# The order of two blocks of TensorE work in every step of the edge passes

## The chip, the cores and the metric

One core of one Trainium2 chip. The time is device microseconds (us) of one execution of the whole program. The kernel before takes 6910.53 us, the median of three runs (6904.11 to 6912.34).

## The reference

A graph with 3125 nodes and 103125 edges, 64 features per node. Four blocks follow each other; each adds its result to the node features and normalises them:

```python
x = layernorm(x + gat_twice(x, edges))              # passes gat1, gat2
x = layernorm(x + transformer_conv_twice(x, edges)) # passes tc1, tc2
x = layernorm(x + point_transformer(x, edges))      # pass pt
x = layernorm(x + light_gcn_twice(x, edges))        # gc1, gc2, as matrix products
```

The first five passes are softmax sums over the edges that end in one node: a logit for each edge (from the source's row, the target's row and, in tc and pt, the edge's own features), a maximum for each target, `w = exp(logit - max)`, and then `sum(w * value) / sum(w)`. The point transformer needs a small network on each edge's coordinates (two layers, each normalised and put through a GELU).

## The kernel before

Edges are sorted by target and cut into two streams that are worked on side by side in partitions 0 to 63 and 64 to 127. Each pass has G = 102 groups; a group is 2 x 512 edges. In a group, edges lie along the free axis, so a softmax over one target's edges is a scan along it.

In step c of a pass the engines work on different groups at once:

- GpSimd (`pass_pool`, L647) fetches the source rows of a group with eight indirect DMAs, up to three groups ahead (three buffers, `U = 3`). SyncE (`pass_sp`) loads the indices, flags, target rows and edge features, and in tc and pt stores count tiles (L586).
- TensorE (`pass_pe`) turns the gathered rows of group c+1 (`turn_sources`: logits part into bank `pS`, values part into `pV`; lines L665, L670, L672), turns the target rows of group c+2 (`turn_targets`, L681) and turns the results back, in two halves that share the one bank `pN` (`turn_back`, L717, L718, L720, L721): the second half of group c-2 and the first half of group c-1. In tc it also makes the scores (L700), in tc and pt two products that count edges by node (`count_product`, L564).
- ScalarE (`pass_act`) in step c first copies the second half of group c-2 out of `pN` and starts its two stores (`evacuate`, L910, L916), then makes the weights of group c (`exponentiate`, L893 to L900), then copies the first half of group c-1.
- VectorE (`pass_dve`) in step c combines logits (L808), spreads the targets (L797), weighs the values of group c-1 (`weigh`, L858), takes the running maximum (L831), the denominators (L866) and numerators (L872) of group c-1, and in tc and pt adds the counts (L575).

In the two gat passes every engine also does a share of the point transformer's small network, in a rhythm of three steps (`mlp_step_pe`, `mlp_step_act`, `mlp_step_dve`): ScalarE does its large share, three GELUs and a root with their table loads, at the end of each step whose number is a multiple of 3 (L387, L345, L322, L326, L349); TensorE multiplies (L314), sums squares (L336), spreads the roots (L370) and turns them (L355, in every third step, ahead of the turned-back half); VectorE scales (L377).

Nothing plans the order: each engine runs its instructions in the order in which the functions write them, and semaphores hold an engine until what it reads is there or what it overwrites is used. The waits that bear on the two blocks are these. `turn_sources(c+1)` waits for the gathered rows of group c+1, for `combined` of group c (L808 of step c) and, before its second half, for `weighed` of group c-1. `turn_back(c-2, 1)` waits for the sums of group c-2 and for `evacuated` of the first half of the same group, since both halves use `pN`. `evacuate(c-2, 1)` waits for `turn_back(c-2, 1)`.

Of the kernel before, what the change touches and what calls it, by code (L numbers as in the profile page):

```python
# [85 lines left out]
def build(nc, a):  # L86
# [15 lines left out]
    def sem(name):  # L102
        if name not in sems:
            sems[name] = ctx.enter_context(nc.semaphore(name))
        return sems[name]

    def need(eng, name, value):

        if not isinstance(value, int) or value > 0:
            eng.wait_ge(sem(name), value)  # L110

    with ctx:
# [171 lines left out]
        def batch_before(kind, it, i):  # L284

            return BATCHES * order(kind) + B // U * it + i
# [64 lines left out]
        def batch_turn(pe, kind, it, i):  # L351
            n = batch_before(kind, it, i)
            pe.wait_ge(sem("mlp_rooted"), n + 1)
            need(pe, "mlp_roots_kept", n)
            pe.transpose(rootT, root[:, :], ident).then_inc(sem("mlp_roots_turned"), 1)  # L355
# [57 lines left out]
        def mlp_step_pe(pe, kind, it, c, place):  # L413

            if place == 1 and c > 0 and mlp_here(it, c - 1):
                mlp_variance(pe, kind, it, c - 1)
            if spread_at(it, c, place) is not None:
                mlp_spread(pe, kind, it, spread_at(it, c, place), last_layer(it, c - 1))
            if place == 1 and mlp_here(it, c):
                if c > 2 * U - 1:  # L420
                    m = last_layer(it, c - 5 if c % U == 1 else c - 4)
                    pe.wait_ge(sem("mlp_scaled"), mlp_done(kind, it, m))
                mlp_product(pe, kind, it, c)
# [73 lines left out]
        def count(kind, it, c):  # L497
            return base(kind) + B * it + c + 1

        def lap(it, c):  # L500

            return B // U * it + c // U

        def head(kind):

            return 3 * B if kind in MLP_IN else B
# [5 lines left out]
        def nload(kind):  # L512
            return 4 if kind.startswith("gat") else 5

        def loads_before(kind):

            return 16 * (G // U) * sum(nload(k) for k in KINDS[:order(kind)])
# [5 lines left out]
        def walk(eng, step, head=B):  # L523

            for c in range(head):
                step(0, c, c == 0, False)
            with eng.Fori(0, (G - B - head) // B) as it:
                for c in range(head, head + B):
                    step(it, c, False, False)
            for c in range(G - B, G):  # L530
                step(0, c, False, c == G - 1)
# [24 lines left out]
        def count_product(pe, kind, it, c, k):  # L556

            if not started(kind, it, c, k):
                return
            m, r = slot(kind, it, c, k), (2 * c + k) % 2  # L560
            pe.wait_ge(sem("window_hots"), m + 1)
            need(pe, "window_added", m)
            for h in range(2):
                last = pe.matmul(pC[:, 0:COLS], low[r][:, h, :], high[r][:, h, :], start=h == 0, stop=h == 1)  # L564
            last.then_inc(sem("window_products"), 1)
# [89 lines left out]
        def pass_pe(pe, kind):  # L655
            gat = kind.startswith("gat")
            edge = None if gat else ident if kind == "pt" else we[int(kind == "tc2")]
            ek = 128 if kind == "pt" else 64

            VS = 2  # L660

            def turn(out, s, half, signal):

                if edge is not None:
                    pe.matmul(out[:, :], edge[0:ek, :], ea[s][0:ek, :], start=True, stop=False)  # L665
                for j in range(J):
                    rows = Gt[s][:, j, :, :].rearrange("p c f -> p (c f)")[:, half:256:2]
                    cols = out[:, T * j:T * j + T]
                    if edge is None:
                        last = pe.transpose(cols, rows, ident)  # L670
                    else:
                        last = pe.matmul(cols, rows, ident, start=False, stop=(j == J - 1))  # L672
                last.then_inc(sem(signal), 1)

            def turn_targets(it, c):
                s = c % U
                n = count(kind, it, c)
                pe.wait_ge(sem(f"loaded{s}"), loads_before(kind) + 16 * nload(kind) * (lap(it, c) + 1))
                need(pe, "spread_out", n - 1)
                for j in range(J):  # L680
                    last = pe.transpose(pX[:, T * j:T * j + T],  # L681
                                        xd[s][:, j, :, :].rearrange("p c f -> p (c f)"), ident)
                last.then_inc(sem("targets_turned"), 1)

            def turn_sources(it, c):
                s = c % U
                n = count(kind, it, c)
                pe.wait_ge(sem(f"{kind}_gathered{s}"), 2 * J * 16 * (lap(it, c) + 1))
                need(pe, "combined", n - 1)
                turn(pS, s, 0, "logits_turned")  # L690
                need(pe, "weighed", n - VS)
                turn(pV[c % VS], s, 1, "values_turned")

            def score(it, c):

                s = c % U
                n = count(kind, it, c)
                pe.wait_ge(sem("combined"), n)
                need(pe, "differences", n - 1)
                pe.matmul(pR[:, :], bones8[:, :], sr[:, :], start=True, stop=True).then_inc(sem("scored"), 1)  # L700

            def turn_back(it, c, k):

                s = c % U
                n = count(kind, it, c)
                pe.wait_ge(sem("denominated"), n)
                pe.wait_ge(sem("numerated"), n)
                if gat:
                    pe.wait_ge(sem("topped"), n)
                need(pe, "evacuated", 2 * n - 2 + k)  # L710
                out = pN[:, :].rearrange("p (j c h f) -> p j c h f", j=2, c=2, h=2)
                for i in range(2):
                    j = 2 * k + i
                    part = den[s][:, T * j:T * j + T]
                    if gat:

                        pe.matmul(out[:, i, :, 1, :], part, even, start=True, stop=False)  # L717
                        pe.matmul(out[:, i, :, 1, :], M[s][:, T * j:T * j + T], odd, start=False, stop=True)  # L718
                    else:
                        pe.transpose(out[:, i, :, 1, :], part, ident)  # L720
                    last = pe.transpose(out[:, i, :, 0, :], num[s][:, T * j:T * j + T], ident)  # L721
                last.then_inc(sem("turned_back"), 1)

            def step(it, c, first, last):
                if kind in ("tc1", "tc2"):
                    score(it, c)
                if gat and c % U == 2 and c > U:
                    batch_turn(pe, kind, it, c // U - 1)
                if not (isinstance(it, int) and B * it + c < 2):
                    turn_back(it, c - 2, 1)  # L730
                if not last:
                    turn_sources(it, c + 1)
                if kind in COUNTED:
                    count_product(pe, kind, it, c, -1)
                if c + 2 < G:
                    turn_targets(it, c + 2)
                if gat:
                    mlp_step_pe(pe, kind, it, c, 0)
                if not first:
                    turn_back(it, c - 1, 0)  # L740
                if gat:
                    mlp_step_pe(pe, kind, it, c, 1)
                if kind in COUNTED:
                    count_product(pe, kind, it, c, 0)

            turn_targets(0, 0)
            turn_sources(0, 0)
            turn_targets(0, 1)
            walk(pe, step, head(kind))
            turn_back(0, G - 2, 1)  # L750
            turn_back(0, G - 1, 0)
            turn_back(0, G - 1, 1)
            if gat:
                mlp_tail_pe(pe, kind)
# [999 lines left out]
```

## Time and profile before

| | us |
|---|---|
| median of three runs | 6910.53 |
| the profiled execution | 6895.42 |
| its span, first to last instruction | 6893.6 |
| PE busy | 4878.8 (71%) |
| DVE busy | 4982.3 (72%) |
| ACT busy | 2629.2 (38%) |
| POOL busy | 4326.5 (63%) |
| gat1, first to last step | 182 to 1423 |
| gat2 | 1605 to 2840 |
| tc1 | 3068 to 4100 |
| tc2 | 4222 to 5272 |
| pt | 5436 to 6492 |

PE is TensorE's matmul queue, PEld its weight loads, DVE VectorE, ACT ScalarE, POOL GpSimd, SP SyncE; a q after a name is the engine's instruction sequencer. A busy share over the whole span mixes five passes with different limits, so the stretches are read one by one.

### The profile page before, as it was taken

What the parts mean: (1) busy time and instruction counts of PE and PEld (TensorE: products, weight loads), DVE (VectorE), ACT (ScalarE), POOL (GpSimd) and SP (SyncE); (2) the same over time, 40 slices, a digit from 0 to 9 for tenths busy, and PEclk for the clock granted to TensorE, in tenths of its full rate; (3) what the DMA queues carried; (4) which work ended last, traced back from release to release, by engine and by line L of the source; (5) the groups of instructions that cost most, each with busy time, mean ns of one, the idle gap of its engine ahead of it and who ended that gap; (6) DMA issues with size and microseconds to landing.
All of it is one profiled execution on the core that took longest, in us unless ns stands there. A gap on an engine that the chain in (4) does not pass through costs nothing. (4 is left out here: it accounts for less than half of the span.)

```text
span 6893.6 us, 102859 instructions
## 1 busy us (share of the span) xinstructions
PE 4878.8 (71%) x23586; PEld 3560.0 (52%) x23586; DVE 4982.3 (72%) x8422; ACT 2629.2 (38%) x4400; POOL 4326.5 (63%) x4380
## 2 busy tenths in 40 slices
PE   1687787855777878637777765777775677777588
PEld 1566666644666666524444443444443445545355
DVE  5666766655667666559999985989987599989711
ACT  0455555543555555423333332333332233333200
POOL 3776666637766666447777757777775577777500
PEclk9676766656777666659999987999997688888799
DMA  5555555525555555327776755667764577767666
GB/s 210 137 141 140 134 136 138 138 66 121 142 139 134 137 137 138 96 64 182 180 181 180 180 146 125 180 173 180 179 173 116 122 189 190 189 185 189 171 220 214
DMA packets 1543547, 1067.59 MB, mean 155 GB/s; under 512 B 746802, under 2 KB 1360184, under 8 KB 1543344
## 3 DMA queue, kind: packets, MB, share of 16 engines
q1 hardware_dynamic: 846236, 486.00, 26.0%
q0 software_dynamic: 140192, 282.81, 17.3%
q10 hardware_dynamic: 556916, 296.64, 14.6%
q8 instruction: 58, 0.95, 0.1%
q14 instruction: 145, 1.19, 0.1%
HBM read 686.65 MB, written 463.12 MB: 167 GB/s over the span
## 5 line engine op out<-in xcount | busy, mean ns | idle before, releaser
L647 POOL DMA_INDIRECT rows<-table,ix x4080 | 4038.1, 990 | 1602.0 <-issue 1225.6
L720 PE MATMUL ps<-cst,den 128*128 128x128 f32 x1224 | 383.1, 332 | 833.1 <-DVE num L872 739.7
L893 ACT ACTIVATE arg<-dl 128x512 f32<-128x512 f32 x510 | 321.4, 630 | 1562.5 <-DVE dl L838 1058.8
L910 ACT ACTIVATE rows<-ps 128x512 f32<-128x512 f32 x1020 | 606.6, 595 | 799.3 <-PE ps L721 795.3
L672 PEld LDWEIGHTS ps<-cst,rows 128*128 128x128 f32 x4896 | 666.6, 203 | 453.2 <-issue 453.2
L797 DVE TENSOR_TENSOR_SCAN ex<-fl,ex,ps 128x512 f32<-128x512 bf16 x510 | 647.0, 1269 | 221.9 <-PE ps L681 221.8
L717 PE MATMUL ps<-cst,den 128*128 128x128 f32 x1632 | 467.1, 381 | 436.5 <-ACT rows L910 297.8
L720 PEld LDWEIGHTS ps<-cst,den 128*128 128x128 f32 x1224 | 196.2, 160 | 1046.8 <-issue 921.1
L672 PE MATMUL ps<-cst,rows 128*128 128x128 f32 x4896 | 735.3, 295 | 0.0
L717 PEld LDWEIGHTS ps<-cst,den 128*128 128x128 f32 x1632 | 362.2, 270 | 619.0 <-issue 352.1
L721 PE MATMUL ps<-cst,num 128*128 128x128 f32 x2040 | 657.4, 334 | 0.0
L872 DVE TENSOR_TENSOR_SCAN num<-ps,num,pv 128x512 f32<-128x512 f32 x510 | 649.1, 1273 | 0.0
L866 DVE TENSOR_TENSOR_SCAN den<-ps,den,wt 128x512 f32<-128x512 f32 x510 | 639.4, 1254 | 0.0
L575 DVE SCALAR_TENSOR_TENSOR M<-M,same,ps 128x400 f32<-128x400 f32 x610 | 382.6, 627 | 272.6 <-PE ps L564 230.9
L900 ACT ACTIVATE ps<-arg 128x512 f32<-128x512 f32 x510 | 304.3, 597 | 561.2 <-DVE num L872 561.1
L858 DVE TENSOR_TENSOR pv<-wt,ps 128x512 f32<-128x512 f32 x510 | 340.8, 668 | 196.8 <-ACT ps L900 196.5
L377 DVE TENSOR_TENSOR scratch<-scratch,ps 128x512 f32<-128x512 f32 x204 | 140.3, 688 | 458.6 <-PE ps L370 449.5
L665 PE MATMUL ps<-ea,we 64*128 64x512 f32 x816 | 465.6, 651 | 0.0
L681 PE MATMUL ps<-cst,xd 128*128 128x128 f32 x2040 | 333.9, 290 | 166.4 <-DMA ea<-in_ea 67.1
L718 PE MATMUL ps<-cst,M 128*128 128x128 f32 x1632 | 431.4, 358 | 0.0
L831 DVE TENSOR_TENSOR_SCAN Nx<-ps,Nx,fl 128x512 f32<-128x512 f32 x306 | 388.9, 1271 | 0.1
L721 PEld LDWEIGHTS ps<-cst,num 128*128 128x128 f32 x2040 | 360.4, 177 | 43.2 <-issue 31.2
(276 smaller groups left out, 9096.1 us busy)
## 6 DMA issues: line engine op xcount, KB each, us to landing
ends<-rows ACTq DMA_DIRECT2D x1020, 256.0 KB
fl<-flags SPq DMA_DIRECT2D x1020, 128.0 KB
xd<-spread SPq DMA_DIRECT2D x1020, 128.0 KB
counts<-M SPq DMA_DIRECT2D x610, 200.0 KB
rows<-table,ix POOLq DMA_INDIRECT x4080
TT<-counts SPq DMA_DIRECT2D x12, 3200.0 KB, 11.1
rows<-counts SPq DMA_DIRECT2D x12, 3200.0 KB, 11.2
spread<-arg SPq DMA_DIRECT2D x51, 512.0 KB, 10.7
```

Source lines behind the costliest of these rows:

```text
L647: pool.indirect_dma_start(out=Gt[s][:, j, h, :], out_offset=None, in_=table[:, :], in_offset=on_axis0(ix[s][:, k:k + 1])) \
L665: pe.matmul(out[:, :], edge[0:ek, :], ea[s][0:ek, :], start=True, stop=False)
L672: last = pe.matmul(cols, rows, ident, start=False, stop=(j == J - 1))
L717: pe.matmul(out[:, i, :, 1, :], part, even, start=True, stop=False)
L718: pe.matmul(out[:, i, :, 1, :], M[s][:, T * j:T * j + T], odd, start=False, stop=True)
L720: pe.transpose(out[:, i, :, 1, :], part, ident)
L721: last = pe.transpose(out[:, i, :, 0, :], num[s][:, T * j:T * j + T], ident)
L797: dve.tensor_tensor_scan(ex[s][:, :], fl[s][:, 0:W], pX[:, :], ex[s - 1][:, W - 1:W], ALU.mult, ALU.add).then_inc(sem("spread_out"), 1)
L831: dve.tensor_tensor_scan(Nx[s][:, 1:W + 1], logit[:, :], fl[s][:, W:2 * W], Nx[s - 1][:, W:W + 1], ALU.max, ALU.add).then_inc(sem("maxima" ...
L866: dve.tensor_tensor_scan(den[s][:, :], decay[:, :], wt[:, :], den[s - 1][:, W - 1:W], ALU.mult, ALU.add).then_inc(sem("denominated"), 1)
L872: dve.tensor_tensor_scan(num[s][:, :], decay[:, :], pv[:, :], num[s - 1][:, W - 1:W], ALU.mult, ALU.add).then_inc(sem("numerated"), 1)
L910: act.activation(O[s][:, :, 2 * k:2 * k + 2, :], pN[:, :].rearrange("p (j c f) -> p c j f", j=2, c=2), ACT.Copy) \
```

## The change

In `step` of `pass_pe`, the block that turns the gathered rows of group c+1 now comes before the block that turns back the second half of group c-2. Both blocks, their waits and everything else stay as they are.

```diff
@@ -726,10 +726,10 @@
                     score(it, c)
                 if gat and c % U == 2 and c > U:
                     batch_turn(pe, kind, it, c // U - 1)
+                if not last:
+                    turn_sources(it, c + 1)
                 if not (isinstance(it, int) and B * it + c < 2):
                     turn_back(it, c - 2, 1)
-                if not last:
-                    turn_sources(it, c + 1)
                 if kind in COUNTED:
                     count_product(pe, kind, it, c, -1)
                 if c + 2 < G:
```

## Rows read from the trace of the kernel before

**Rows 1.** Stretches gat1, tc1, pt: length, busy PE, PEld, DVE, ACT, POOL, clock, DMA

```profile
182.00:1423.00 1241.00, 977.18 (x4933) 828.00 (x4931) 858.36 (x1133) 676.28 (x1047) 836.20 (x800) 0.69 0.51 136
...
3068.00:4100.00 1032.00, 769.43 (x3828) 481.49 (x3827) 951.97 (x1813) 359.36 (x602) 760.95 (x797) 0.98 0.70 178
...
5436.00:6492.00 1056.00, 764.85 (x3628) 526.57 (x3626) 950.71 (x1816) 359.47 (x603) 757.92 (x797) 0.83 0.71 187
```

**Rows 2.** Waits in gat1: who waited for whom, us in total, times, longest

```profile
PE ps L717 <- ACT rows L910: 140.1, 32, 4.9
```

**Rows 3.** Timeline of gat1: start, us, engine, line, tiles, count, idle before and releaser

```profile
923.61 0.69 DVE L838 TENSOR_TENSOR dl<-sl,Nx 128x512 f32<-128x512 f32 x1
...
925.32 1.33 PE L670 MATMUL ps<-cst,rows 128*128 128x128 f32 x8
925.56 0.60 ACT L910 ACTIVATE rows<-ps 128x512 f32<-128x512 f32 x1 [0.78 <-PE ps L721]
...
926.49 0.60 PE L681 MATMUL ps<-cst,xd 128*128 128x128 f32 x4
...
927.39 0.63 ACT L893 ACTIVATE arg<-dl 128x512 f32<-128x512 f32 x1 [1.23 <-issue]
...
929.63 0.58 ACT L910 ACTIVATE rows<-ps 128x512 f32<-128x512 f32 x1
...
938.02 0.58 ACT L910 ACTIVATE rows<-ps 128x512 f32<-128x512 f32 x1
...
938.66 0.80 PE L717 MATMUL ps<-cst,den 128*128 128x128 f32 x2 [4.64 <-ACT rows L910]
...
949.20 0.69 DVE L377 TENSOR_TENSOR scratch<-scratch,ps 128x512 f32<-128x512 f32 x1 [1.09 <-PE ps L370]
```

**Rows 4.** Two stretches of one cycle in gat1, columns as in group 1

```profile
927.39:938.60 11.21, 6.63 (x50) 5.49 (x48) 10.39 (x14) 11.05 (x16) 7.38 (x8) 0.89 0.53 140
938.66:960.73 22.07, 19.15 (x89) 15.75 (x90) 14.85 (x21) 8.99 (x15) 14.05 (x14) 0.65 0.47 131
```

**Rows 5.** Timeline of gat1 five cycles later, columns as in group 3

```profile
1112.03 1.79 PE L670 MATMUL ps<-cst,rows 128*128 128x128 f32 x8
...
1113.66 0.60 PE L681 MATMUL ps<-cst,xd 128*128 128x128 f32 x4
...
1116.69 0.60 ACT L910 ACTIVATE rows<-ps 128x512 f32<-128x512 f32 x1 [0.31 <-PE ps L721]
```

**Rows 6.** Timeline of one step of tc1

```profile
3508.67 1.02 PE L700 MATMUL ps<-sr,bones 128*128 128x512 f32 x2
...
3509.53 0.27 PE L720 MATMUL ps<-cst,den 128*128 128x128 f32 x1
...
3510.06 0.29 PEld L665 LDWEIGHTS ps<-ea,we 64*128 64x128 f32 x2 [0.17 <-issue]
...
3514.35 0.50 PE L564 MATMUL ps<-sl,low 128*128 128x400 f16 x2
...
3514.78 0.63 ACT L893 ACTIVATE arg<-dl 128x512 f32<-128x512 f32 x1 [4.02 <-DVE dl L838]
...
3517.72 0.60 ACT L900 ACTIVATE ps<-arg 128x512 f32<-128x512 f32 x1 [1.12 <-DVE num L872]
...
3519.37 0.66 DVE L858 TENSOR_TENSOR pv<-wt,ps 128x512 f32<-128x512 f32 x1
```

**Rows 7.** Timeline of one step of pt

```profile
5809.49 0.50 PE L564 MATMUL ps<-dc,low 128*128 128x400 f16 x2
...
5810.34 0.47 PE L720 MATMUL ps<-cst,den 128*128 128x128 f32 x1 [0.35 <-ACT rows L910]
```

**Rows 8.** Waits in pt, columns as in group 2

```profile
DVE M L575 <- PE ps L564: 77.3, 82, 2.8
...
PE ps L720 <- ACT rows L910: 10.6, 31, 0.4
```

**Rows 9.** Lines of POOL in pt: shapes, count, busy, mean ns, idle before, releasers

```profile
L647 POOL DMA_INDIRECT rows<-table,ix x797 | 758.2, 951 | 282.8 <-issue 236.0 <-DMA ix<-in_src_g 44.4 <-PE ps L672 2.4
```

## The prediction, made before the changed kernel ran

> **What bounds the kernel now.** I read the stretches of the passes first [rows 1], because the chain that ended last covers only the tail of the program. In tc1 and pt VectorE is busy 952 of 1032 us and 951 of 1056 us: about 9.3 us of each 10.1 to 10.4 us step. In gat1 nobody is: VectorE 858 and TensorE 977 of 1241 us. So tc and pt run close to one engine's own work, and gat runs round a loop of waits that has to be found. gat2, within a few us of gat1, and tc2, like tc1, are read from the same rows.
>
> In gat1 the waits [rows 2] show TensorE idle 32 times, 4.4 us each, for ScalarE's copy L910: once in three steps. The timeline shows the loop [rows 3, 4]. Call A the step whose number is a multiple of 3, B and C the two after it. In step A TensorE turns back the second half of group c-2; ScalarE has waited for just that (L910 at 925.56, idle 0.78). Then ScalarE goes without a pause: the stores, the weights (L893 at 927.39), the other half (L910 at 929.63), the small network's share, and at 938.02 the copy L910 for which TensorE has been idle 4.64 us (L717 at 938.66). It is busy 11.05 of the 11.21 us up to there [rows 4]. From 938.66 on the loop is TensorE's: busy 19.15 of 22.07 us, at a granted clock of 0.65, with VectorE's scaling waiting for it (L377, 1.09 idle) and its two short idles answered by VectorE; at 960.73 the next step A's half has been turned back. One turn of this loop is three steps, (1112.03 - 925.32) / 5 = 37.3 us [rows 3, 5]. It has no slack but the one named below.
>
> **The change, gat.** It removes and adds no instruction; eight transposes (L670) go ahead of the turned-back half. Everything behind the pair on TensorE starts when it did: the sum of the two blocks is the same. What moves is the end of the half, later by the length of the L670 block, from L670 to the next line L681.
>
> In step A that end releases ScalarE, so the loop is longer by the block: 926.49 - 925.32 = 1.17 us in the cycle shown [rows 3]. Does anything absorb it? L893 could use VectorE's differences from 924.30 on (L838, 923.61 + 0.69), so it is held by the copy and its stores alone. After the weights ScalarE copies the first half of group c-1, and for that it sometimes waits for TensorE: not at all at 929.63, but 0.31 us in the cycle at 1112, where the block is 1113.66 - 1112.03 = 1.63 [rows 5]. That wait is slack: TensorE's end of this half does not move. So the first costs 1.17 - 0 and the last 1.63 - 0.31 = 1.32. The pattern repeats every six cycles; the six, worked out alike, are 1.17, 0.88, 1.14, 0.54, 1.01, 1.32, mean 1.01. From step 12 to step 99 each gat pass has 30 steps A, so 60 x 1.01 = 61 us. The bounds are the least of the six and a block of 1.71 (four of them have it) with no slack: 0.54 x 60 = 32 and 1.71 x 60 = 103.
>
> In step C the same delay falls on a copy after which ScalarE waits for VectorE anyway, and in step B the copy (938.02) follows other work of ScalarE without idle: nothing. The first eleven steps of a pass wait for gathered rows; there the half now stands behind that wait. I take 0, since the gathers set the pace there.
>
> **The change, tc.** Here the order puts the half behind `turn_sources`, ahead of the count product L564, for which VectorE waits. The half no longer waits for the first half's copy out of the shared bank; but that wait cost the matmuls nothing: L700's two passes fill the time and L720 follows at 3509.53 without idle [rows 6]. So L564 stays where it is. The one unknown is the seam: a weight load of `turn_sources` comes 0.17 late after short transposes (L665, 3510.06). Behind L700 this may vanish, behind L672 another may appear. Bounds 0.17 x 204 steps = 35 us either way; I take 0, because the seam moves and does not go.
>
> ScalarE must hide the later copy. The half now ends about when L564 starts, 3514.35, the copy begins there, and L893 follows 1.83 later (as 925.56 to 927.39 in [rows 3]): 3516.2 in place of 3514.78, 1.4 late. L900 has waited 1.12 for VectorE, so it is 0.3 late and ends at 3518.6; L858 needs it at 3519.37. 0.7 us of cover is left. Without it each 0.1 us over would cost 306 x 0.1 = 31 us in tc and pt.
>
> **The change, pt.** There is no score between the count product and the half, and TensorE does idle: L564 ends at 5809.99, L720 starts at 5810.34, 0.35 after [rows 7]. `turn_sources` can fill that (its logits are free, VectorE's first instruction of the step being done). VectorE waits for the second count product in 82 steps, 77.3 us [rows 8], so what TensorE saves VectorE saves. TensorE's idle is recorded 31 times, 10.6 us [rows 8]; in the other 51 waiting steps the count product runs at the lower of the two clock levels and covers more; I give them 0.2 each. Sum 10.6 + 10.2 = 21 us saved. Bounds: 0, and 44, since GpSimd works or issues 758.2 + 236.0 of the 1056 us and waits 44.4 for indices [rows 9]; a faster pass would next be late for gathered rows.
>
> A rule of the Trainium skill bears on this (TensorE: Matmul & The Clock Gate, section HAM oscillation): pauses between bursts of matmuls drop the array to half rate, and each burst then starts slow. The rows agree that far: clock 0.98 in tc1 with one pause a step, 0.83 in pt with two [rows 1]. By the rule pt, left with one, would come near tc1's clock and save the whole 44, a net of 17 us less than below. I stay with 21: pt has less matmul work per step than tc1, so the one pause that is left is no shorter.
>
> **Sum.** 61 + 0 - 21 = 40 us. The profiled execution would go from 6895.42 (span 6893.6, 1.8 around it) to 6935; the median of the runs shown is 15 us above that execution, so 6910.5 + 40 = 6950 us.
>
> **The rivals.**
>
> Faster (chance 0.09): TensorE's clock in the loop. The stretch from 938.66 runs at 0.65 [rows 4]. Bringing rows forward, and another spacing of the bursts, may let the higher level (2.4 GHz) come earlier in it. A clock of 0.70 would shorten its 19.15 us by 1.4 a cycle: 61 - 84 - 21 = -44, 6867 us. It decides from 0.7 us a cycle on (40 / 60). For it: the clock alone makes one and the same block last 1.17 or 1.63 us [rows 3, 5]. Against it: what comes between the idle and step A is untouched.
>
> No change (0.18): ScalarE's loop takes up more of the delay than I see, every cycle costing the least of the six (32 us), while pt gains 21 to 44: +11 to -12, about 6911. For it: the waits on either side of each link shift too. Against: the loop's ScalarE part is without gaps [rows 4].
>
> Slower still by the clock (0.07): TensorE's idle of 4.64 grows by the delay, and by the same rule of the skill longer pauses mean more time at half rate. A clock of 0.60 in the stretch costs 1.6 a cycle: 61 + 96 - 21 = 136, 7047 us. Against: after 4.64 us of idle the stretch already begins at the low level.
>
> Slower by a lost cover (0.05): ScalarE's 0.7 us in tc and pt is used up, say by stores that take longer to issue, and 0.3 us more per step reach VectorE: 40 + 306 x 0.3 = 132, 7043 us.
>
> **How the numbers follow.** The forecast has 0.61; its own range, from 32 and 103 in gat narrowed to six-cycle means of 0.75 to 1.3 (45 to 78), pt's 10 to 35 and a third of tc's 35, is 6922 to 6980. The range that should hold 8 in 10 reaches down past most of the no-change case and a little above: 6902 to 6990. This measurement tells about 0.2% (14 us) from no change. Faster takes 0.09 and a thin edge of the no-change case: 0.10. Same takes the rest of that case and the forecast's lower edge: 0.19. Slower: 0.71.
>
> **What would show it.** Right: gat1 and gat2 longer by some 30 us each; in step A, L670 directly behind L314, and the copy L910 later by the block; TensorE's idle for ScalarE's copy longer than 4.64. pt shorter by about 21, its L665 right behind L564, VectorE's wait for L564 smaller; tc unchanged, L858 still without a wait. Wrong: gat stretches of the old length, L858 in tc waiting for L900, L665 or L670 waiting for gathered rows in the middle of a pass, or a granted clock in gat or pt that moved by more than 0.03.

## The result, and the profile after

The changed kernel takes 7089.89 us (median of four runs, 7078.32 to 7100.49) against 6911.43 for the kernel before, run beside it: a ratio of 1.0255, 95% interval 1.0228 to 1.0281. That is 176 us slower, where the prediction said 40, and outside its range (6902 to 6990). The profiled execution took 7100.49, its span 7098.7.

The stretches of gat1, gat2, tc1, tc2 and pt of the changed kernel, with the columns of [rows 1] (length, busy PE, PEld, DVE, ACT, POOL, granted clock, DMA share, GB/s; `x` is a count of instructions):

```profile
183.00:1472.00 1289.00, 1027.92 (x4931) 871.40 (x4930) 858.78 (x1133) 672.38 (x1047) 847.98 (x799) 0.68 0.51 131
1657.00:2946.00 1289.00, 1023.02 (x4932) 867.44 (x4930) 858.34 (x1132) 670.58 (x1045) 846.86 (x802) 0.68 0.51 131
3180.00:4254.00 1074.00, 795.74 (x3828) 487.07 (x3826) 945.49 (x1813) 344.52 (x601) 756.39 (x796) 0.95 0.65 171
4376.00:5459.00 1083.00, 807.14 (x3830) 492.83 (x3828) 947.60 (x1816) 343.81 (x601) 756.23 (x796) 0.94 0.64 170
5624.00:6700.00 1076.00, 747.38 (x3631) 543.50 (x3630) 946.56 (x1816) 349.75 (x603) 757.88 (x797) 0.82 0.67 183
```

Every pass is longer: gat1 by 48 us and gat2 by 54, tc1 by 42 and tc2 by 33, pt by 20. VectorE's busy time is what it was, within 7 us a pass; it waits more in between.

**gat.** One cycle in gat1 of the changed kernel, to be read beside [rows 3] (start, us, engine, line, tiles, count, idle before and its releaser):

```profile
905.94 2.07 PE L314 MATMUL ps<-h1T,wd 7*128 7x512 f32 x2 [0.78 <-DVE scratch L377]
907.93 1.99 PE L670 MATMUL ps<-cst,rows 128*128 128x128 f32 x8
...
909.71 0.64 PE L717 MATMUL ps<-cst,den 128*128 128x128 f32 x2
...
912.09 0.60 ACT L910 ACTIVATE rows<-ps 128x512 f32<-128x512 f32 x1 [2.70 <-PE ps L721]
...
913.90 0.63 ACT L893 ACTIVATE arg<-dl 128x512 f32<-128x512 f32 x1 [1.21 <-issue]
...
924.53 0.58 ACT L910 ACTIVATE rows<-ps 128x512 f32<-128x512 f32 x1
...
925.17 0.79 PE L717 MATMUL ps<-cst,den 128*128 128x128 f32 x2 [5.34 <-ACT rows L910]
```

As forecast, L670 stands directly behind L314 and ahead of the turned-back half, the copy L910 waits for it (2.70 instead of 0.78), the weights L893 follow, and TensorE's idle for the later copy grew from 4.64 to 5.34. The two parts of the loop follow, with the columns of the stretches above. The first line is ScalarE's part, the other two are TensorE's part in two cycles that follow each other, from its restart to the end of step A's half:

```profile
913.90:925.17 11.27, 5.71 (x43) 4.81 (x43) 10.77 (x14) 11.06 (x16) 8.38 (x8) 0.89 0.52 133
925.17:951.02 25.85, 22.95 (x99) 19.47 (x100) 14.90 (x20) 8.99 (x15) 17.35 (x16) 0.59 0.50 136
885.63:912.05 26.42, 23.52 (x98) 20.13 (x99) 14.91 (x20) 8.88 (x15) 17.18 (x17) 0.56 0.50 129
```

Over 52 such cycles of gat1 and gat2, ScalarE's part went from 11.96 to 11.27 us on average, TensorE's from 23.79 to 26.14, and the cycle from 37.62 to 39.27 (1.86 more lies between the two parts, in both kernels).

**tc.** VectorE now waits for stores of count tiles: it writes three buffers in turn, and may not write one whose last store has not landed. Its waits in tc1, as in [rows 8] (us in total, times, longest); before, the second line had 5.8 us in 13 times:

```profile
DVE M L575 <- PE ps L564: 85.8, 75, 5.5
DVE M L575 <- DMA counts<-M: 37.4, 27, 3.4
```

And some steps last 14.7 to 15.9 us instead of 10.1. The timeline of one of them, tc1 of the changed kernel, from the stores of the turned-back rows (L916) on:

```profile
3419.92 1.18 ACTq L916 DMA_DIRECT2D ends<-rows  x2
...
3422.43 2.67 SPq L586 DMA_DIRECT2D counts<-M  x2
...
3424.23 1.12 PE L665 MATMUL ps<-ea,we 64*128 64x512 f32 x2
...
3426.21 0.63 DVE L575 SCALAR_TENSOR_TENSOR M<-M,same,ps 128x400 f32<-128x400 f32 x1 [1.65 <-DMA counts<-M]
...
3433.57 0.32 PE L720 MATMUL ps<-cst,den 128*128 128x128 f32 x1 [3.68 <-DVE num L872]
...
3435.97 2.07 PE L665 MATMUL ps<-ea,we 64*128 64x512 f32 x2
...
3444.70 0.69 PE L564 MATMUL ps<-sl,low 128*128 128x400 f16 x2
...
3445.53 0.63 DVE L575 SCALAR_TENSOR_TENSOR M<-M,same,ps 128x400 f32<-128x400 f32 x1 [5.53 <-PE ps L564]
```

Read it downwards. VectorE waits 1.65 for a count store; its numerators (L872) come later, so TensorE's pause ahead of L720 is 3.68 instead of the usual 2.6; behind that pause TensorE's L665 lasts 2.07 where it lasted 1.12 (the lower of the two clock levels, 1.2 against 2.4 GHz); the count product L564 is late and VectorE loses 5.53. The granted clock is 1.00 in the first of the two L665 rows and 0.50 from the second up to the count product. There were 5 such steps in tc1 and 7 in tc2, each behind a count store wait of 1.1 to 1.8. A pause of that length does not always bring one: of 36 pauses ahead of L720 that lasted over 3 us in tc1 and tc2, 12 were followed by a long step.

In [rows 6] the half had been turned back ahead of L665; now it is behind, so its stores are issued later in the step, 2.5 us ahead of the count stores L586. In the same step of the kernel before they came 6.9 us ahead:

```profile
3510.93 0.94 ACTq L916 DMA_DIRECT2D ends<-rows  x2
...
3515.63 0.47 SPq L621 DMA_DIRECT2D ea<-in_ea  x1
...
3517.84 2.18 SPq L586 DMA_DIRECT2D counts<-M  x2
```

**pt.** The waits in pt, to be read beside [rows 8]; before, the first and third line were 25.0 (26 times) and 2.5 (2 times):

```profile
DVE M L575 <- DMA counts<-M: 69.8, 39, 3.4
DVE M L575 <- PE ps L564: 55.9, 57, 2.4
...
PE ps L665 <- DMA rows<-table,ix: 13.2, 10, 2.4
```

The wait that was to shrink shrank, from 77.3 to 55.9, but the wait for count stores grew by 45, and TensorE met the gathered rows. What the smaller wait is worth is seen with the four buffers below.

### The profile page after: what moved, and what is told of

Same layout as the page of the kernel before. It is cut to its first block and busy times, and to the rows that moved or that the text cites. A ratio compares the mean times of both kernels' runs of the same rounds, so it can differ in the third digit from the quotient of the medians.

```text
span 7098.7 us, 102859 instructions
## 1 busy us (share of the span) xinstructions
PE 5019.0 (71%) x23586; PEld 3679.6 (52%) x23586; DVE 4966.8 (70%) x8422; ACT 2583.7 (36%) x4400; POOL 4340.8 (61%) x4380
## 5 line engine op out<-in xcount | busy, mean ns | idle before, releaser
L910 ACT ACTIVATE rows<-ps 128x512 f32<-128x512 f32 x1020 | 603.3, 592 | 2231.3 <-PE ps L721 2228.6
L720 PE MATMUL ps<-cst,den 128*128 128x128 f32 x1224 | 345.3, 305 | 886.0 <-DVE num L872 871.0
L672 PEld LDWEIGHTS ps<-cst,rows 128*128 128x128 f32 x4896 | 716.8, 216 | 479.2 <-issue 479.2
L672 PE MATMUL ps<-cst,rows 128*128 128x128 f32 x4896 | 788.6, 310 | 0.0
L717 PE MATMUL ps<-cst,den 128*128 128x128 f32 x1632 | 474.8, 387 | 428.1 <-ACT rows L910 292.4
L720 PEld LDWEIGHTS ps<-cst,den 128*128 128x128 f32 x1224 | 185.4, 151 | 962.5 <-issue 962.5
L872 DVE TENSOR_TENSOR_SCAN num<-ps,num,pv 128x512 f32<-128x512 f32 x510 | 649.0, 1273 | 0.0
L893 ACT ACTIVATE arg<-dl 128x512 f32<-128x512 f32 x510 | 321.1, 630 | 892.8 <-issue 529.0
L721 PE MATMUL ps<-cst,num 128*128 128x128 f32 x2040 | 631.6, 323 | 0.0
L858 DVE TENSOR_TENSOR pv<-wt,ps 128x512 f32<-128x512 f32 x510 | 340.4, 667 | 275.6 <-ACT ps L900 275.5
L665 PE MATMUL ps<-ea,we 64*128 64x512 f32 x816 | 487.4, 679 | 0.1
L681 PE MATMUL ps<-cst,xd 128*128 128x128 f32 x2040 | 351.7, 301 | 167.1 <-DMA ea<-in_ea 68.3
L718 PE MATMUL ps<-cst,M 128*128 128x128 f32 x1632 | 448.8, 371 | 0.0
L670 PEld LDWEIGHTS ps<-cst,rows 128*128 128x128 f32 x1632 | 306.9, 221 | 219.8 <-issue 137.5
L670 PE MATMUL ps<-cst,rows 128*128 128x128 f32 x1632 | 364.1, 388 | 59.8 <-DMA rows<-table,ix 53.0
L681 PEld LDWEIGHTS ps<-cst,xd 128*128 128x128 f32 x2040 | 294.8, 161 | 201.7 <-DMA ea<-in_ea 69.7
```

Source lines behind the costliest of these rows:

```text
L681: last = pe.transpose(pX[:, T * j:T * j + T], xd[s][:, j, :, :].rearrange("p c f -> p (c f)"), ident)
L872: dve.tensor_tensor_scan(num[s][:, :], decay[:, :], pv[:, :], num[s - 1][:, W - 1:W], ALU.mult, ALU.add).then_inc(sem("numerated"), 1)
L910: act.activation(O[s][:, :, 2 * k:2 * k + 2, :], pN[:, :].rearrange("p (j c f) -> p c j f", j=2, c=2), ACT.Copy) \
```

## The experiments

The table has the stretches of one profiled execution of each kernel, in whole us from the first L808 of a pass to its last, with the ratio of the whole kernel's time to that of the kernel before. "Weights first", "four buffers" and "filler" are remedies, explained where they are tried:

| kernel | ratio | gat1 | gat2 | tc1 | tc2 | pt |
|---|---|---|---|---|---|---|
| before | 1 | 1241 | 1235 | 1032 | 1051 | 1056 |
| changed | 1.0255 | 1289 | 1289 | 1075 | 1083 | 1076 |
| order in gat only | 1.0156 | 1291 | 1289 | 1062 | 1057 | 1052 |
| order in tc only | 1.0080 | 1235 | 1235 | 1059 | 1067 | 1049 |
| order in pt only | 1.0044 | 1234 | 1238 | 1062 | 1044 | 1068 |
| changed, weights first | 1.0126 | 1238 | 1239 | 1060 | 1068 | 1071 |
| order in gat, A only | 1.0162 | 1290 | 1289 | 1049 | 1043 | 1053 |
| order in gat, B and C only | 1.0015 | 1234 | 1235 | 1049 | 1034 | 1050 |
| order in gat, half block | 0.9973 | 1237 | 1228 | 1043 | 1048 | 1056 |
| before, late stores | 1.0069 | 1241 | 1238 | 1062 | 1054 | 1076 |
| changed, four buffers | 1.0130 | 1288 | 1289 | 1034 | 1036 | 1047 |
| changed, filler | 1.0128 | 1291 | 1289 | 1031 | 1031 | 1072 |
| before, four buffers | 0.9934 | 1236 | 1234 | 1036 | 1036 | 1032 |
| before, four buffers, filler | 0.9875 | 1237 | 1242 | 1008 | 1009 | 1036 |
| changed, all three | 0.9919 | 1241 | 1235 | 1013 | 1011 | 1043 |
| before, all three | 0.9871 | 1237 | 1242 | 1008 | 1009 | 1037 |
| before, half block, four buffers, filler | 0.9848 | 1236 | 1225 | 1006 | 1007 | 1036 |

Under one order gat and pt repeat within some 10 us from execution to execution; tc does not (tc1 of the old order 1032 to 1062): the number of long steps differs. So where long steps occur, a change of tc by less than 30 us is not read from two executions.

### Which pass pays

The order in one kind of pass alone: `early` is `gat`, then `kind in ("tc1", "tc2")`, then `kind == "pt"`.

```diff
-                if not last:
+                if early and not last:
                     turn_sources(it, c + 1)
                 if not (isinstance(it, int) and B * it + c < 2):
                     turn_back(it, c - 2, 1)
+                if not early and not last:
+                    turn_sources(it, c + 1)
```

> The new order in the two gat passes alone; the other passes keep the old one. If the passes add up, each paying in its own place (the comparison of the two profiles: gat1 1241 to 1289, gat2 1235 to 1289), the kernel is 102 us slower than before, 7013 (7000 to 7025). The first form of the sum, a mean delay of 1.01 us a cycle, gave +61 (6972). A rival that the cost of one pass is the loss of the chip as a whole (a clock granted lower after a burst in an earlier pass, so that a later pass pays) would leave tc1, tc2 and pt longer than before here too, and the total above 7030.

> The new order in tc1 and tc2 alone. The prediction said 0 (bounds -35 to +35). If the passes add up, the kernel is 75 us slower than before, 6986 (6970 to 7000), with tc1 near 1074 and tc2 near 1083 as with the order in all passes. If instead the tc passes were only longer because the gat pass ahead of each left something behind (the clock, an order of the queues), it is within 15 us of before.

> The new order in pt alone. The prediction's sum for it was -21 (6890). If the passes add up, it is 20 us slower than before, 6931 (6920 to 6940): VectorE's waits for the second half's logit product fall by 21 and those for the store of the window counts rise by 45.

(What this expectation calls the logit product is the count product L564.)

Measured: 1.0156 (1.0121 to 1.0192), 1.0080 (1.0054 to 1.0105) and 1.0044 (1.0023 to 1.0065), that is +108, +55 and +30 us of 6911. They add up to 193, near the 176 of the whole, so the passes pay each in its own place. gat came out as its profiles had said and not as the sum of 61; tc is above the 35 that bounded it; pt has the other sign; in its kernel VectorE's wait for the count product went from 77.3 to 51.3 and that for count stores from 25.0 to 68.1, about as expected. In the gat kernel tc1 and tc2 have seven long steps under the old order. So the long steps are not the new order's alone: over tc1 and tc2 together, six executions with the old order there had 2, 7, 5, 3, 3 and 2 of them, three with the new order 12, 8 and 9.

### gat: ScalarE's order

In every third gat step of the changed kernel ScalarE makes the weights ahead of the copy and its stores:

```diff
-                if not (isinstance(it, int) and B * it + c < 2):
-                    evacuate(it, c - 2, 1)
-                exponentiate(it, c)
+                weights_first = gat and c % U == 0
+                if weights_first:
+                    exponentiate(it, c)
+                if not (isinstance(it, int) and B * it + c < 2):
+                    evacuate(it, c - 2, 1)
+                if not weights_first:
+                    exponentiate(it, c)
```

> The new order everywhere, and in the gat steps with c % 3 == 0 ScalarE makes the weights of group c before it evacuates the second half of group c-2; nothing is left out. Theory (ScalarE, in order, holds the weights behind an evacuation that the turned rows now delay): the wait of VectorE's product with the weights (before the change 3.99 to 4.3 us at that place) is gone, and the two gat passes come back to about their old length, so some 100 us less than with the change alone, 6990 (6960 to 7010). Rival (the gat passes lose to TensorE's clock, which fell to 0.68 of full speed in them, or to transfers): the passes stay near 1289 each, 7090 (7070 to 7110).

Measured: 1.0126 (1.0086 to 1.0166), 6975 us, 89 under the change alone by the two ratios. Both gat passes are back at the old length, with TensorE's order still the new one:

```profile
183.00:1421.00 1238.00, 998.76 (x4931) 843.58 (x4930) 858.53 (x1133) 670.81 (x1048) 841.68 (x799) 0.69 0.52 136
```

So the whole loss in gat goes through the copy that stands ahead of the weights. One detail of the expectation missed: VectorE's wait for the weights is not gone but back at its old size (97 us in this stretch; 92 before, 131 with the change alone).

### gat: which step, and how much of the block

The order in gat in the steps with `c % U == 0` alone (`early = gat and c % U == 0`), and in the other two of three alone (`c % U != 0`):

> The new order in the gat passes only, and there only in every third step (c % 3 == 0), where ScalarE's weights stand behind the evacuation. Theory (the block costs where it stands between TensorE's restart and the weights, and nowhere else): all of what the new order cost in the gat passes, +85 to +125 over before, ratio 1.012 to 1.018. Rival (it cost by what the other two steps of the three do to TensorE's clock ahead of that place): half of it or less, under +60.

> The complement: the new order in the gat passes only in the two steps of three with c % 3 != 0. Theory: 0 within 15, or a small gain, since the logits of the next group come earlier and nothing that sets the end comes later. Rival (clock): +40 or more. If the two kernels' changes don't add up to the +111 of the whole, the steps act on each other through the clock.

Measured: 1.0162 (1.0137 to 1.0188) and 1.0015 (0.9995 to 1.0036). All of the loss sits in step A, and none that is clear of noise in B and C, as the prediction had placed it. gat1 of the two kernels:

```profile
182.00:1472.00 1290.00, 1016.23 (x4934) 859.70 (x4932) 858.74 (x1133) 673.32 (x1046) 845.06 (x800) 0.68 0.50 131
```

```profile
182.00:1416.00 1234.00, 989.64 (x4933) 837.34 (x4931) 858.84 (x1134) 673.62 (x1048) 838.14 (x800) 0.69 0.52 137
```

Half of the block ahead, in the gat passes alone (`turn_sources` takes the half as a new argument; its own lines are left out here):

```diff
+                if gat and not last:
+                    turn_sources(it, c + 1, 0)               # logits into pS
                 if not (isinstance(it, int) and B * it + c < 2):
                     turn_back(it, c - 2, 1)
                 if not last:
-                    turn_sources(it, c + 1)
+                    turn_sources(it, c + 1, 1 if gat else None)   # values into pV
```

> The gat passes alone, with half of the moved block: the gathered rows' logits are turned ahead of the second half's turn-back, their values behind it, as before. Theory (each microsecond that stands ahead of the turn-back delays ScalarE, and all behind it, by as much, with next to no slack): the half block, some 0.85 us at the lower clock, costs half of the +111 that the whole block cost in these passes, +45 to +60 (ratio 1.0065 to 1.009). Rivals: ScalarE has about 0.9 us of slack, then 0 to +15; or the delay is a step (the lower clock that the new place brings to a whole stretch, not the block's length), then +90 or more.

Measured: 0.9973 (0.9945 to 1.0000). No loss at all: the linear theory falls, and the rival with slack fits better. But slack is not all of it. ScalarE's part of the loop is 11.32 us, so its slack is used up already (11.96 to 11.27 with the whole block). TensorE's part rose by only 0.39 us, to 24.19. It has two kinds of cycle, here one of each in gat1 of this kernel:

```profile
821.37:847.15 25.78, 22.88 (x95) 19.40 (x96) 15.21 (x21) 8.99 (x15) 18.99 (x19) 0.57 0.52 141
860.27:883.20 22.93, 20.03 (x94) 16.64 (x95) 14.90 (x20) 8.88 (x15) 14.71 (x15) 0.65 0.51 136
```

The same work takes 22.9 us at a granted clock of 0.65 or 25.8 at 0.57. The kernel before has both kinds too; [rows 4] show a quick one, and this is a slow one of it:

```profile
900.47:925.53 25.06, 22.16 (x90) 18.79 (x91) 14.85 (x21) 8.99 (x15) 15.38 (x16) 0.57 0.47 131
```

Of 52 cycles 16 are quick before the change (22.23 us on average, the slow ones 24.48), 26 with half the block ahead (22.89 and 25.48), and none with the whole block. What sets the kind was not isolated; that the counts differ so is measured.

### tc and pt: the stores

The old order of TensorE, but in tc and pt ScalarE issues the stores of a turned-back half at the head of the weights instead of behind the copy (the lines that take the two DMAs out of `evacuate`, and those for the last groups of a pass, are left out here):

```diff
             def exponentiate(it, c):
                 act.wait_ge(sem("differences"), n)
+                if not gat and not (isinstance(it, int) and B * it + c < 2):
+                    store(it, c - 2)        # the two DMAs of evacuate(it, c - 2, 1)
```

> TensorE's order of the kernel before, everywhere; in tc1, tc2 and pt alone ScalarE issues the two stores of a group's turned-back rows about 4 us later in the step, just ahead of the weights, which is where the new order puts them. Theory (the late stores share the transfer engines with the loads of the step and with the stores of the window counts, and VectorE then waits for its count buffers): VectorE's waits for the count stores rise as in the changed kernel, from 5.8, 5.4 and 25.0 in tc1, tc2 and pt to about 35, 33 and 68, and the time rises by most of what the new order cost in these passes alone (47 and 32): +50 to +90 over before. Rival (it is the place of the two blocks on TensorE): these waits stay near 6, 6 and 25 and the time within 15 of before.

Measured: 1.0069 (1.0043 to 1.0096), +48 us. The waits for count stores in tc1 and in pt:

```profile
DVE M L575 <- DMA counts<-M: 35.8, 28, 2.5
```

```profile
DVE M L575 <- DMA counts<-M: 56.0, 41, 2.8
```

From 5.8 and 25.0, with TensorE's order untouched. So the later stores alone bring these waits, and 48 us (30 to 66 by the interval) of the 85 that tc and pt cost in the single-pass kernels. In pt the stores account for the length (1076), but not for TensorE's wait for gathered rows, which stays at 2.6 there.

How the stores of one engine delay those of another can be read from SyncE's issues. In this kernel's tc1 the count store comes 2.9 us after the load ahead of it (L621):

```profile
3317.55 0.48 SPq L621 DMA_DIRECT2D ea<-in_ea  x1
3320.92 2.33 SPq L586 DMA_DIRECT2D counts<-M  x2
```

In the kernel before it came 1.7 us after (from 3515.63 + 0.47 to 3517.84 above). Between the two SyncE reads two registers from on-chip memory (L583, L584), which tell where the store goes. In this kernel ScalarE's stores are issued just ahead of them (from 3316.86 on in the step shown), in the kernel before 4.7 us ahead of L621. With these stores in flight the reads take 0.88 and 0.67 us (medians in tc1) instead of 0.27 each. From issue to landing the first count store of a step takes about as long as before, 2.6 us against 2.4. In the changed kernel it is issued only 0.3 later, but takes 3.4. In both it lands 1.0 us later in the step (all of these are medians of tc1). The Trainium skill (DMA: Bandwidth & Descriptors, section Issuing engines are not separate DMA queues) says that transfers issued by different engines run on the same 16 DMA engines and interleave. The changed kernel agrees, with 3.4 us in place of 2.4; in the kernel with late stores the delay lies ahead of the issue.

A fourth count buffer for the changed kernel, so that the wait falls away (the lines that count the stores of each buffer are left out here):

```diff
-        acc = [t[:, 0:COLS] for t in M]
+        acc = [t[:, 0:COLS] for t in (*M, msq)]
...
-            m, r = slot(kind, it, c, k), (2 * c + k) % 3
+            m, r = slot(kind, it, c, k), (2 * c + k) % 4
```

> The changed kernel with four buffers of window counts in turn instead of three, so that VectorE writes a buffer one half group later; nothing is left out. Theory as for the later stores: the waits for count stores (37.4, 31.5 and 69.8 in tc1, tc2 and pt of the changed kernel) fall to under 5 each and the kernel is 50 to 110 us faster than the change alone, near 7010. Rival: what VectorE no longer waits for there it waits for at the logit product or the gathered rows, and the time stays within 20 of the changed kernel's 7090.

Measured: 1.0130 (1.0105 to 1.0156), 86 us under the change alone by the two ratios. No wait for a count store is left, and no step of tc is over 13 us; tc1 and tc2 are 1034 and 1036, against 1036 and 1036 with four buffers in the old order. In tc, then, nearly all that the new order costs goes through the count stores. pt takes 1047 against 1032. There TensorE waits for gathered rows, the next thing to be late (pt of this kernel; in the old order with four buffers the first of these waits is 1.5):

```profile
PEld ps L665 <- DMA rows<-table,ix: 30.2, 16, 3.7
PE ps L665 <- DMA rows<-table,ix: 21.3, 13, 3.0
```

The forecast saving of pt shows where these rows are on time. In the steps from the 13th on in which TensorE did not wait for them, nor in the step before (68 of 89 in the new order, all 89 in the old), a step lasts 10.10 us on average in the new order and 10.24 in the old, both with four buffers; with all three remedies, below, it is 10.01 against 10.28. Over the 102 steps that would be an estimated 14 to 28 us saved. The late rows take it back, and 6 to 14 us more (1043 against 1037 and 1047 against 1032).

### tc: the clock

Ten matmuls in the pause of each tc step of the changed kernel:

```diff
+                if kind in ("tc1", "tc2") and not first:
+                    need(pe, "evacuated", 2 * count(kind, it, c - 1) - 2)
+                    for _ in range(10):
+                        pe.matmul(pN[:, 0:128], bones8[:, :], ident, start=True, stop=True)
                 if not first:
                     turn_back(it, c - 1, 0)
```

> The changed kernel with ten more matmuls a step in tc1 and tc2, which write a PSUM area that the next turn-back overwrites, in the 2.7 us in which TensorE waits for VectorE's numerators; they change no result. Theory (the steps of 14.8 us, 5 in tc1 and 7 in tc2 of the changed kernel, come from the lower clock that follows TensorE's pauses): no step is over 13 us, tc1 and tc2 come to 1045 to 1055 each, the kernel 50 us faster than with the change alone, 7040. Rival (they come from a transfer or a wait, and the low clock is what follows): as many long steps as before, 7090 or later by what the added matmuls hold up.

Measured: 1.0128 (1.0102 to 1.0154), 88 us under the change alone by the two ratios, more than the 50 expected (tc1 and tc2 are 1031 each). tc1 of this kernel, its clock, and its waits for the stores:

```profile
3180.00:4211.00 1031.00, 996.26 (x5829) 698.34 (x5828) 947.83 (x1814) 344.47 (x602) 756.11 (x797) 0.99 0.66 178
```

```profile
DVE M L575 <- DMA counts<-M: 42.2, 32, 2.5
```

The store waits are still there (42.2), the long steps are not, and the clock is 0.99. With the fourth buffer the store waits went, and the long steps with them. In the changed kernel's long steps, then, both took part: the store wait that lengthens TensorE's pause, and the low clock behind it. The rival, that the low clock only follows, does not fit: it expected as many long steps as before. Store waits are not the only trigger: under the old order some long steps, both of the kernel before in tc2 among them, had only a wait of 0.5 to 0.8 for the count product ahead. What brought those on was not isolated.

### The same remedies under the old order

Four buffers alone, and four buffers with the filler, each in TensorE's old order:

> TensorE's order of the kernel before, with four buffers of window counts instead of three. Its waits for count stores sum to 36 us (5.8, 5.4, 25.0). If each is time of the step, 25 to 36 us faster than before, near 6880 by the median of before in the first comparison less 30, that is 0.996 of it; if the wait for the logit product takes their place, no change within 10 us.

> TensorE's order of the kernel before, with four count buffers and the ten filling matmuls in tc1 and tc2. If the store waits and the lower clock cost time each by itself, tc1 and tc2 come under 1025 each, the kernel 0.985 to 0.990 of before. If both only fed the same long steps, tc stays at 1031 to 1036 as with four buffers alone, 0.993.

Measured: 0.9934 (0.9908 to 0.9960) and 0.9875 (0.9847 to 0.9903). The buffers bring 46 us (28 to 64 by the interval), the 36 of waits or somewhat more; no long step of tc is left either. With the filler tc1 falls from 1036 to 1008 at a clock of 1.00, as VectorE's waits for the count product halve. They are, in tc1 of the two kernels:

```profile
DVE M L575 <- PE ps L564: 40.6, 49, 2.0
DVE msq L575 <- PE ps L564: 40.2, 50, 2.1
```

```profile
DVE msq L575 <- PE ps L564: 21.9, 48, 0.7
DVE M L575 <- PE ps L564: 19.4, 47, 0.5
```

All three remedies (weights first, four buffers, filler), in the new order and in the old one:

> The new order with all three remedies: the weights ahead of the evacuation in every third gat step, four count buffers, ten filling matmuls in tc1 and tc2. Theory (the new order cost nothing but by ScalarE's order, the store waits, the long steps and pt's wait for gathered rows): gat passes near 1238, tc as in the old order with the same remedies, pt near 1046, so 10 to 25 us above the old order with four buffers and filler, about 0.990 to 0.994 of before. Rival (something of the order itself is left, on TensorE): over 0.996.

> The same three remedies in TensorE's old order. In the old order ScalarE's weights do not wait long for the evacuation ahead of them, so the turned order of ScalarE should bring 0 within 12 us against the kernel with four buffers and filler alone; a rival has it gain as much as ScalarE's evacuation takes (1.28 us times 64 turns, 80 us), another has it lose by a later evacuation, 10 to 40 us.

Measured: 0.9919 (0.9891 to 0.9947) and 0.9871 (0.9843 to 0.9899). ScalarE's turned order brings nothing in the old order, as expected. With all three costs taken out the new order is still about 31 us behind by the medians (6841 against 6810); the two profiled executions are 17 apart, and put 6, 2 and 6 us of it in tc1, tc2 and pt, where TensorE waits for gathered rows. The rest stays open.

The half block on top of the best old-order kernel:

> The old order with four count buffers and the ten filling matmuls in tc, and in the gat passes the logits alone turned ahead of the turn-back. If the half block's ratio of 0.9973 is a gain, it adds to 0.9875: 0.984 to 0.986 (gat passes 4 and 7 us shorter, as in the profiles, give 0.986); if it is the scatter of the runs, 0.9875.

Measured: 0.9848 (0.9805 to 0.9891), 6786 us, the quickest of all and ahead of both kernels. Against 0.9875 the intervals overlap; the gat passes of its profile are 2 and 16 us shorter. Whether the half block is a gain by itself is not settled.

## Why the prediction was wrong

**gat, 61 us, measured 102 by the profiles and 108 by the kernel with that part alone: right mechanism, mis-sized term.** The place (step A only), the carrier (ScalarE's copy and stores ahead of the weights) and the free steps B and C were each shown by a kernel. The term "block minus slack", mean 1.01 us a cycle, came out as 39.27 - 37.62 = 1.65. Its two parts were nearly right: the six blocks had a mean of 1.61, and in the new place the block took 1.71 and 1.78 in turn (907.93 to 909.71 above); the slack taken off was 0.60, and ScalarE's part gave 0.69. What failed is the sentence that everything behind the pair on TensorE starts when it did: it held the rest of TensorE's part fixed, and this part lost its quick cycles. The slow cycles grew by 26.14 - 24.48 = 1.66, which is the block; the quick ones that are gone add 16/52 x (24.48 - 22.23) = 0.69; so 1.66 + 0.69 - 0.69 = 1.66, the 1.65 measured but for rounding. That the stated upper bound, 103, is near what happened is a coincidence: it stood for a block of 1.71 without slack, and the slack was there. The rival "slower still by the clock" had a part of this, but reckoned with a fall from 0.65; [rows 4] had shown a quick cycle, and 36 of 52 were already near 0.57.

**tc, 0, measured +75 by the profiles, +55 by the part alone: the step that failed.** The step is "ScalarE must hide the later copy": it asked what the move does to TensorE and to ScalarE's 0.7 us of cover, and took a later copy to be free while the cover held. The cover held: L858 does not wait for L900 in the changed tc. It did not ask what else the copy issues: two stores of 256 KB that went some 4 us later, just ahead of SyncE's count stores, which then landed 1.0 us later in the step, and for which VectorE waits with only three buffers (tc1 5.8 to 37.4 us, tc2 5.4 to 31.5). And it did not price a longer pause of TensorE by the clock. A sign of that was in the profile of the kernel before: the prediction read tc2 from the rows of tc1, but tc2 had two steps of 16.0 us, each with a wait of over 6.5 for the count product.

**pt, -21, measured +20 (+30 by the part alone): the term was right, the sum lacked two.** TensorE's idle ahead of L720 (10.6 us) is gone and VectorE's wait for the count product fell by 21.4, as forecast; the steps without a late row, with four buffers, put the saving at 14 to 28. That 21.4 is so close is in part luck, as half of the 21 was a guess of 0.2 us in 51 steps. Missing were the count stores, which took 45 more, and the gathered rows, which took some 11 more on TensorE. The prediction had named the rows as the next to be late, but only as a bound on the saving; why they are late under the new order stays open.

**The ranges.** The forecast's own range, 6922 to 6980, is narrower than its terms give end to end (45 - 35 - 12 to 78 - 10 + 12, that is 6909 to 6990). The result lies beyond both.

**The rule of the Trainium skill** (TensorE: Matmul & The Clock Gate, section HAM oscillation) was weighed for pt, where by the prediction's reading it would have brought the clock up; the clock stayed (0.83 before, 0.82 after). It bore on tc instead, and in the other direction: behind a pause of 3.68 the matmuls of L665 run at half rate (2.07 us against 1.12), and where the pause is filled no long step is left; but behind 24 of the 36 pauses over 3 us none came either. Of the signs named, gathered rows that are late in mid-pass came; tc1's clock fell by 0.03, to 0.95, a sign that the prediction had looked for in gat and pt only.

**The rivals.** "Lost cover by stores that take longer to issue" named the stores, but as a delay of ScalarE; what they delayed was SyncE's stores. No rival had transfers beside each other as the mechanism.

## What to carry to other kernels

When a step moves, list every transfer that hangs behind it and look at what those transfers will run beside. Here the engine that paid was one with three buffers that waits for another queue's stores, and a fourth buffer ended the wait. Read a term whose size depends on the clock from many cycles and carry its worst value to the new place, because a move can take away the quick cycles. A pause that another engine sets can cost more behind it than it lasts: in the step shown a wait of 1.65 us led to one of 5.53.

## What was not expected of the hardware

One and the same stretch of TensorE's work in gat takes 22.2 or 24.5 us on average, at a granted clock of about 0.65 or 0.57, in cycles that follow each other. Ten matmuls a step that compute nothing raised TensorE's busy time in tc1 from 777 to 976 us and made the pass 28 us shorter (1036 to 1008). Half of a block of transposes moved ahead cost nothing where the whole cost 108 us. Two register reads of SyncE took 0.88 and 0.67 us instead of 0.27 with another engine's stores in flight, and held up SyncE's own store by 1 us.
